# Attention: narrower value matmuls, sums of weights taken apart, evenly spread maxima

**Profile.** How to read it: one execution, slowest core, us unless ns; L and a number is a source line. 1 busy time by engine, 2 the same in 40 slices (tenths; PEclk the granted TensorE clock), 3 DMA queues, 4 the chain that set the end, 5 groups by cost and what they waited for, 6 DMA issues and landing times. The chain is left out here.

```text
span 8015.3 us, 110092 instructions
## 1 busy us (share of the span) xinstructions
PE 7001.9 (87%) x33817; PEld 3051.9 (38%) x33817; DVE 5893.6 (74%) x8779; ACT 4141.7 (52%) x4543; POOL 1473.9 (18%) x824
## 2 busy tenths in 40 slices
PE   4767777777777989999999999999999996999999
PEld 1223222232323434444444444444444442444433
DVE  6999999999994367677777767777676774544444
ACT  3555555555543436666565666656666563333333
POOL 2555565555551000000000000000000000000000
PEclk8888888888888989999999999999999997999999
DMA  2222222212223520100001010000101002111111
GB/s 86 74 69 66 72 69 73 71 66 74 69 71 111 164 79 7 35 6 16 25 7 35 7 35 6 16 25 7 35 6 35 6 13 86 61 59 72 48 72 61
DMA packets 181564, 398.63 MB, mean 50 GB/s; under 512 B 31503, under 2 KB 94759, under 8 KB 178482
## 3 DMA queue, kind: packets, MB, share of 16 engines
q1 hardware_dynamic: 172850, 383.56, 14.8%
q0 software_dynamic: 8192, 8.67, 0.4%
HBM read 314.04 MB, written 78.08 MB: 49 GB/s over the span
## 5 line engine op out<-in xcount | busy, mean ns | idle before, releaser
L1155 ACT ACTIVATE at_ex<-at_ps_s,score_scale 128x1024 f32<-128x1024 f32 x2048 | 2281.8, 1114 | 1531.1 <-PE at_ps_s L1253 1217.9
L1164 DVE TENSOR_REDUCE at_mx<-at_ps_m 128x1 f32<-128x512 f32 x4160 | 2617.7, 684 | 402.6 <-PE at_ps_m L1230 265.3
L1269 PE MATMUL at_ps_o<-at_ex,at_v 128*64 128x512 f32 x8192 | 2148.1, 598 | 23.7 <-issue 23.5
L664 PE MATMUL l_psy<-l_st,l_ident 128*128 128x512 f32 x2064 | 1204.6, 738 | 629.9 <-POOL l_st L590 579.7
L1230 PE MATMUL at_ps_m<-at_k_max,at_q 96*64 96x512 f16 x8320 | 1660.2, 384 | 32.0 <-DVE at_identm L1199 15.5
L1253 PE MATMUL at_ps_s<-at_q,at_k_main 99*64 99x512 f16 x8196 | 1516.5, 381 | 26.7 <-issue 20.3
L590 POOL TENSOR_TENSOR l_st<-l_st,l_bcb 128x1024 f32<-128x1024 f32 x512 | 1203.3, 2350 | 1025.7 <-DVE l_last L482 705.5
L504 DVE TENSOR_TENSOR_SCAN l_st<-l_dec,l_last,l_psd 128x512 f32<-128x512 f32 x1024 | 1248.9, 1258 | 0.5
L664 PEld LDWEIGHTS l_psy<-l_st,l_ident 128*128 128x128 f32 x2064 | 472.2, 238 | 1347.9 <-POOL l_st L590 723.2
L1253 PEld LDWEIGHTS at_ps_s<-at_q,at_k_main 99*64 99x64 f16 x8196 | 513.5, 111 | 904.3 <-issue 759.2
L375 ACT ACTIVATE l_dec<-l_dt,l_neg_a 128x512 f32<-128x512 f32 x1024 | 652.4, 711 | 350.5 <-DVE l_st L504 350.1
(11 more groups left out here) (211 smaller groups left out, 4473.7 us busy)
## 6 DMA issues: line engine op xcount, KB each, us to landing
l_bcb<-bc_rows SPq DMA_DIRECT2D x259, 512.0 KB, 3.7
ex_gb<-gates SPq DMA_DIRECT2D x17, 2048.0 KB, 7.1
at_v<-v_rows SPq DMA_DIRECT2D x36, 512.0 KB, 4.5
v_rows<-qkv_vt SPq DMA_DIRECT2D x64, 256.0 KB, 2.9
at_k_max<-k_parts SPq DMA_DIRECT2D x108, 128.0 KB, 2.7
at_k_main<-k_parts SPq DMA_DIRECT2D x108, 128.0 KB, 2.7
at_q<-q_parts SPq DMA_DIRECT2D x195, 64.0 KB, 2.0
l_xb<-in_x SPq DMA_DIRECT2D x18, 512.0 KB, 6.2
```

The costliest lines, as they stand in the source:

```text
L664: ins = t.matmul(psy[:, m], ident[:], st[:, n % SLOTS, m], start=(n == 0), stop=(n == NS - 1), skip_group_check=True)
L1155: nc.scalar.activation(ex[:, k % EX], ps_s[:, k % 2], ACT.Exp, scale=scale_col).then_inc(ex_ready, 1)
L1164: v.tensor_reduce(mx[:, u // (2 * QT), u % (2 * QT):u % (2 * QT) + 1], ps_m[:, u % BANKS], AX.X, ALU.max)\
L1269: ins = t.matmul(ps_o[s * P // 2:(s + 1) * P // 2], v_sb[:, k, s * 2 * HD:(s + 1) * 2 * HD], ex[:, k % EX, s], start=(k == 0), stop=(k == ...
```

**Timings so far.**

| what | value |
|---|---|
| median of 3 runs | 8008.76 us (8007.3 to 8014.02) |
| the profiled execution, its own time | 8016.99 us |
| its span in the profile | 8015.3 us |
| TensorE matmul busy | 7001.9 us, 87% |
| VectorE busy | 5893.6 us, 74% |
| ScalarE busy | 4141.7 us, 52% |
| GpSimd busy | 1473.9 us, 18% |

**Task.**

```python
t = x.reshape(B_, C_, H_ * W_).transpose(0, 2, 1)        # tokens: 2 x 4096 x 256
t = t + attn(_ln_t(t)); t = t + moe(_ln_t(t))            # 8 experts, best 2 of a token

def attn(x):                                             # d = 32, scale = C ** -0.5
    qkv = (x @ w_qkv.T).reshape(B, N, 3, H, d).transpose(2, 0, 3, 1, 4)
    q, k, v = (qkv[0], qkv[1], qkv[2])
    attn = jnp.einsum('bhnd,bhmd->bhnm', q, k) * scale
    attn = attn - jnp.eye(N) * -1000000000.0
    attn = softmax(attn / temperature[0], axis=-1)
    out = jnp.einsum('bhnm,bhmd->bhnd', attn, v)
    return out.transpose(0, 2, 1, 3).reshape(B, N, C) @ w_proj.T + b_proj
```

**Modification.**

- Values: for each key tile and head, two matmuls (one for each half of the queries, 256 moving columns) with the 32 columns of values alone stand in place of one with 64 stationary and 512 moving columns. The four matmuls of a key tile write to four bands of 32 partitions.
- Sums: GpSimd adds the exponentials of two neighbouring key tiles, and four matmuls with a stationary operand of ones make the sums of that pair. The last two tiles of a turn are summed by TensorE without GpSimd.
- Maxima: two units in every slot in place of three in some, and the stream of units runs 12 slots further ahead, so that a turn works on the maxima of the next turn in its first 20 slots and on those of the turn after it in the last 12.
- The split of the maxima into parts, without its first reduction, moves from VectorE to GpSimd (7 steps, between pairs 9 and 10). The stores of the output move to SyncE, in 8 pieces, during the next turn. There are 8 buffers of exponentials in place of 4, and 4 of queries in place of 2.
- The DRAM tensors of the output and the sums get one more leading row for the first, empty store, and the expert layer reads them from row 1 on.

```diff
+    PAIRS = NKT // 2 - 1
+    EX = 8
+    ES = 5
+    QB = 4
+    LEAD = 12
+    TURN_AT = 10
+    SPLIT = 7
+    EARLY = ES
+    QH = T // 2
+    GROUPS = [(qh, s, slice(HD * (2 * qh + s), HD * (2 * qh + s + 1))) for qh in range(2) for s in range(2)]
...
+            def store_out(turn, go, co):
+                bo, xo = go // HP, go % HP
+                sp.wait_ge(o_copied, turn + 1)
+                for qh, s, rows in GROUPS:
...
         @block.gpsimd
         def _(pool):
+            def split_shift(tau):
...
+                pool.wait_ge(max_final, tau + 1)
+                pool.wait_ge(parts_turned, tau + 1)
+                step(g.tensor_tensor(mrow[:, 1], mrow[:, 0], unit[:], ALU.mult))
...
+                step(g.tensor_tensor(mp[:, 2], mrow[:, 2], mp[:, 1], ALU.subtract))
...
+            def add_pair(turn, i):
+                pair = turn * PAIRS + i
+                pool.wait_ge(ex_ready, turn * NKT + (2 * i + 2))
+                pool.wait_ge(es_used, pair + 1)
+                e = 2 * i % EX
+                g.tensor_tensor(es[:, i % ES], ex[:, e], ex[:, e + 1], ALU.add).then_inc(es_ready, 1)
...
+                    for i in range(PAIRS):
+                        if i == (NKT - LEAD) // 2:
+                            split_shift(gi * KC + c + 1)
+                        add_pair(gi * KC + c, i)
...
         def _(act):
...
-                        act.wait_ge(ex_used, n + 1)
+                        act.wait_ge(v_used, n + 1)
+                        if k % 2 == 0 and k != EX - 2:
+                            i = (k - EX) // 2 if k >= EX else (k + NKT - EX) // 2 - PAIRS
+                            act.wait_ge(es_ready, g * (KC * PAIRS) + (c * PAIRS + i + 1 + EARLY))
...
         def _(dve):
...
+                    for k in range(NKT):
+                        for m in range(2):
+                            u = 2 * (k + LEAD) + m
+                            if u < UNITS:
+                                take_max(turn + 1, (c + 1) % 2, u)
+                            else:
+                                if u - UNITS == TURN_AT:
+                                    copy_parts(turn + 2)
+                                if u == UNITS:
+                                    dve.wait_ge(max_final, turn + 1)
+                                take_max(turn + 2, c % 2, u - UNITS)
+                            if u == UNITS - 1:
+                                last_max(turn + 1, (c + 1) % 2)
+                            if k == 0 and m == 0:
+                                copy_out(turn)
...
         def _(pe):
...
+            def turn_parts(tau):
+
+                wait_bank(tau, TURN_AT)
+                pe.wait_ge(split_steps, SPLIT * (tau + 1))
...
-            def values(turn, n, gen, k, s):
...
-                ins = t.matmul(ps_o[s * P // 2:(s + 1) * P // 2], v_sb[:, k, s * 2 * HD:(s + 1) * 2 * HD],
-                               ex[:, k % EX, s], start=(k == 0), stop=(k == NKT - 1), skip_group_check=True)
...
+            def values(turn, gen, k):
+                pe.wait_ge(ex_ready, turn * NKT + k + 1)
+                if k == 0:
+                    pe.wait_ge(o_copied, turn + 1)
+                if k % PK == 0:
+                    pe.wait_ge(v_loaded[k // PK], 16 * gen)
+                for qh, s, rows in GROUPS:
+                    ins = t.matmul(ps_o[rows, 0:QH], v_sb[:, k, s * 2 * HD:s * 2 * HD + HD],
+                                   ex[:, k % EX, s, qh * QH:(qh + 1) * QH], start=(k == 0), stop=(k == NKT - 1),
+                                   skip_group_check=True)
+                if k < NKT - 2:
+                    ins.then_inc(v_used, 1)
+
+            def sums(turn, i):
+
+                pe.wait_ge(es_ready, turn * PAIRS + (i + 1 + EARLY))
+                for qh, s, rows in GROUPS:
+                    ins = t.matmul(ps_o[rows, QH:T], ones[:], es[:, i % ES, s, qh * QH:(qh + 1) * QH],
+                                   start=False, stop=False, skip_group_check=True)
+                ins.then_inc(es_used, 1)
+
+            def last_sums(k):
+                for qh, s, rows in GROUPS:
+                    ins = t.matmul(ps_o[rows, QH:T], ones[:], ex[:, k % EX, s, qh * QH:(qh + 1) * QH],
+                                   start=False, stop=(k == NKT - 1), skip_group_check=True)
+                ins.then_inc(v_used, 1)
...
                     for k in range(NKT):
-
                         for s in range(2):
                             if k + 1 < NKT:
...
+                        unit(k, 0)
+                        if k > 1:
+                            values(turn, g + 1, k)
+                        unit(k, 1)
+                        if k == 1:
+                            values(turn, g + 1, 0)
+                            values(turn, g + 1, 1)
+                        if k % 2 and k > 1:
+                            sums(turn, (k - 3) // 2)
+                        if k >= NKT - 2:
+                            last_sums(k)
```

More of the change, by code:

```diff
@@ L1033, in attention_layer @@
     identm = sb("identm", [P, P], BF16)
+    ones = sb("ones", [P, HD])
     k_main = sb("k_main", [QR, 2, L], F16)
@@ L1036, in attention_layer @@
     v_sb = sb("v", [P, NKT, 2 * 2 * HD])
-    q_st = [sb(f"q{j}", [QR, 2, T], F16) for j in range(2)]
-    mx = sb("mx", [P, KC, 2 * QT])
-    mrow = sb("mrow", [P, 4, 2 * QT])
+    q_st = [sb(f"q{j}", [QR, 2, T], F16) for j in range(QB)]
+    mx = sb("mx", [P, 2, KC, 2 * QT])
+    mrow = sb("mrow", [P, 3, 2 * QT])
     mp16 = sb("mp16", [P, 2, 2 * QT], F16)
     mp = sb("mp", [P, 3, 2 * QT])
+    unit = sb("unit", [P, 2 * QT])
+    none = sb("none", [P, 2 * QT])
     mpt = sb("mpt", [3 * 2 * QT, P], F16)
     ex = sb("ex", [P, EX, 2, T])
+    es = sb("es", [P, ES, 2, T])
     o_sb = sb("o_sb", [P, T])
@@ L1053, in attention_layer @@
     v_loaded = [sem(f"v_loaded{p}") for p in range(PIECES)]
-    q_loaded = [sem(f"q_loaded{j}") for j in range(2)]
+    q_loaded = [sem(f"q_loaded{j}") for j in range(QB)]
     shift_stored = sem("shift_stored")
-    shift_loaded = [sem(f"shift_loaded{j}") for j in range(2)]
+    shift_loaded = [sem(f"shift_loaded{j}") for j in range(QB)]
     max_scores = sem("max_scores")
     max_taken = sem("max_taken")
+    max_final = sem("max_final")
     split_steps = sem("split_steps")
@@ L1063, in attention_layer, with slot_of @@
     ex_ready = sem("ex_ready")
-    ex_used = sem("ex_used")
+    v_used = sem("v_used")
+    es_ready = sem("es_ready")
+    es_used = sem("es_used")
     o_copied = sem("o_copied")
     o_stored = sem("o_stored")
+    def slot_of(u):
+        return u + (1 if u >= TURN_AT else 0)
     def load_rows(eng, dst, parts, g, order, cols, signal):
@@ L1090, in load_q, with load_shift @@
             def load_q(g, c):
-                load_rows(sp, q_st[c % 2][0:3 * HD], q_parts, g, (0, 0, 1), slice(c * T, (c + 1) * T), q_loaded[c % 2])
-            def load_shift(count, g, c):
-                sp.wait_ge(parts_copied, count)
+                load_rows(sp, q_st[c % QB][0:3 * HD], q_parts, g, (0, 0, 1), slice(c * T, (c + 1) * T), q_loaded[c % QB])
+            def load_shift(turn, g, c):
+                sp.wait_ge(parts_copied, turn + 2)
                 place = shift_parts[ds1(g // HP), c, :, ds1(g % HP)]
@@ L1099, in load_shift @@
                                  mpt[n * 2 * QT:(n + 1) * 2 * QT]).then_inc(shift_stored, 16)
-                sp.wait_ge(shift_stored, 48 * count)
-                sp.dma_start(q_st[c % 2][3 * HD:QR], place.rearrange("a n b s t -> n (a b s) t")).then_inc(shift_loaded[c % 2], 16)
+                sp.wait_ge(shift_stored, 48 * (turn + 1))
+                sp.dma_start(q_st[c % QB][3 * HD:QR], place.rearrange("a n b s t -> n (a b s) t")).then_inc(shift_loaded[c % QB], 16)
+            def store_out(turn, go, co):
+                bo, xo = go // HP, go % HP
+                sp.wait_ge(o_copied, turn + 1)
+                for qh, s, rows in GROUPS:
+                    half = slice(qh * QH, (qh + 1) * QH)
+                    sp.dma_start(o_rows[ds1(go), s, :, co, half].rearrange("o d t -> (o d) t"), o_sb[rows, 0:QH])\
+                        .then_inc(o_stored, 16)
+                    sp.dma_start(sum_rows[ds1(bo), co, ds1(xo), s, half].rearrange("a b t -> (a b) t"),
+                                 o_sb[rows.start:rows.start + 1, QH:T]).then_inc(o_stored, 16)
             load_q(0, 0)
@@ L1105, in _ @@
                 load_kmax(0, p)
+            load_q(0, 1)
             for p in range(PIECES):
                 load_kmain_v(0, p)
-            load_shift(1, 0, 0)
+            load_shift(0, 0, 0)
             with sp.Fori(0, G) as g:
@@ L1112, in _ @@
                     turn = g * KC + c
-                    gn, cn = (g, c + 1) if c + 1 < KC else ((g + 1) % G, 0)
-                    sp.wait_ge(ex_used, EX + NKT * turn)
-                    load_q(gn, cn)
+                    nxt = (g, c + 1) if c + 1 < KC else ((g + 1) % G, 0)
```

(194 more changed lines are left out.)

12 lines of the change are left out of this document (1 added, 11 removed).

**Effect.** The edit cost 3.8% of the run time.

The changed kernel takes 8314.35 us (median of 4 runs, 8314.23 to 8319.47), the kernel before 8008.31 us: a ratio of 1.0382, 95% interval 1.0364 to 1.0400. It is slower by 306 us, where 338 us less was forecast.

What follows compares the result with a forecast made beforehand. TensorE was taken to bound attention. Over 64 turns, 6.5 us saved less 1.5 us lost gives 320 us; plus 30 us idle time, less 16 us for the lead, about 335 us gained: 7670 us, range 7530 to 7830.

Steps and rivals of the forecast that it cites:

- TensorE bounds the attention stage: Attention stage: TensorE sets the pace, busy 3564 of 3650 us at a granted clock of 0.99.
- The 57 us a turn: Attention on TensorE: the length of one of 64 turns before the change, 57 us.
- a group of values costs 0.43 us: Value matmuls on TensorE: four of 32 columns side by side, each with half the moving columns, 0.43 us in place of 0.86.
- The rival way to end slower: Value matmuls: only two of four run at once, sums add 14.6 us a turn, about 8900 us; slower had chance 0.11.
- issuing need not be the limit: TensorE in attention: spacing as short as 0.05 us for a pair says issuing matmuls need not limit.
- 6.5 us less a turn, and about 50 us is left, with waits: TensorE turn: values fall from 27.5 to 13.7 us, sums add 7.3 us; 6.5 us less, about 50 us left.
- The rest of the sum: TensorE turn: 28 us of units and scores, under 1 us of diagonals, about 50 us in all with waits.
- the split on GpSimd would hold the sums: Attention: seven split steps between two pairs hold the sums, and TensorE behind them, for an estimated 1.5 us a turn.
- 2.35 us: Pair sums on GpSimd: about 2.35 us needed for a pair, where two slots give 3.1 us.
- The 16 us for the longer lead: Start of attention: filling the longer lead costs 24 units at 0.65 us, 16 us once.
- The 30 us for more even spreading: Attention: even spreading removes 30 us of the present idle time.

**Why the prediction was wrong.**

The main cause of the loss: TensorE pays 0.24 to 0.25 us whenever it goes from matmuls with 64 stationary columns to matmuls with 32 and back, and the change puts 47 such stretches into each of the 64 turns of attention. That is 47 x 64 x 0.24 = 722 us, and the prediction had no term for it. The change had left scores and maxima in 64 columns. With these too in 32 columns, and nothing else touched, the kernel took 7595.26 us in place of 8314.35 us, 719 us less, and was faster than the kernel before (8006.91 us).

In the changed kernel's trace the loss shows as intervals from start to start: a group of four 32-column value matmuls holds TensorE for 0.57 us where a 64-column matmul follows and for 0.46 us where another 32-column one does, and the 64-column unit ahead of it for 0.31 to 0.33 us in place of 0.22. At these borders the weight load starts together with its matmul; within one width it starts 0.22 us ahead of it, under the matmuls before. The load takes 0.11 us, and one way costs 0.12 to 0.13 us. That the lost overlap is the whole mechanism was not isolated by a run. The busy share does not show it (TensorE was busy 99% of the stage), nor does the granted clock (0.99 before and after). The Trainium skill, on the page TensorEngine Tiling (Array Packing) in the section Tiling Modes, says that changing the tiling mode, and not just the tile, drains TensorE; by that rule a change from the 128x64 to the 128x32 mode costs time at each border, and the trace agrees, with 0.12 us one way and 0.13 us the other.

Point by point:

- That TensorE bounds the attention stage was right; it still does. The 57 us a turn were the stretch of 3650 us divided by 64, but that stretch holds only some 62 turns. A turn was 58.6 us. This did not bear on the direction.
- That a group of values costs 0.43 us if its four 32-column matmuls run side by side was right: 0.44 us among others of 32 columns. The rival way to end slower, only two of four at once with 8900 us, was wrong, although the time did end slower.
- That issuing need not be the limit, by a spacing of 0.05 us seen between two pairs, was right as far as it went: with twice the instructions for scores and maxima, four bands still take 0.21 us. But the rows behind it were pairs of 64 columns among others of 64 columns. None of them had a change of width in it.
- The step that failed is the sum: "6.5 us less a turn, and about 50 us is left, with waits". It added up groups by their own length and had no term for going from one width to the other. That term is 47 x 0.25 = 11.8 us a turn, where the narrower values and sums save 6.4 us (27.5 less 13.8 and 7.3). With it, and the 28 us of units and scores and 1.2 us of diagonals and turning, the turn comes to 62.1 us. Measured are 63.1 us, so 1.0 us is left for waits, against 2.0 us before the change (27.5 + 28 + 1.1 = 56.6 of 58.6 us).
- The rest of the sum was about right. With all matmuls in 32 columns, so with no border between the groups, a turn took 51.9 us where about 50 us was forecast, and the kernel 7595.26 us where 7670 us was.
- That the split on GpSimd would hold the sums, and TensorE behind them, for 1.5 us a turn was wrong. The seven steps take 2.0 us on GpSimd, 0.20 us each, but in the changed kernel no wait of TensorE is put down to GpSimd. Even with all in 32 columns and turns of 51.9 us, the waits for pair sums came to 8.4 us in a stretch of 3100 us, and those for VectorE's maxima to 19.2 us. A pair took 2.36 us, where 2.35 us was taken from the state space layer.
- The 16 us for the longer lead were right: the first turn starts 64.3 us behind the first matmul of attention, before about 48.0 us. With a turn's 4.5 us more, 288 us in all, that makes 304 us, and 306 were measured.
- The 30 us for more even spreading were too small, if anything. With values and sums as before the change and all else of it kept, the kernel took 7960.91 us, 46 us less than before, where 30 less 16 us would be 14. Which of the spread, the split and the moved stores brings it was not separated.

How the loss grows with the borders was measured by changing the order of the matmuls alone. With the pair sums beside the values (31 stretches a turn) the kernel took 8042.06 us; with the values of two tiles and their sum together (16 stretches) it took 7891.42 us, though units then come in fours and wait for VectorE. The other reading, that the short matmuls themselves are dear, fell with a variant that kept as many value matmuls of the same 256 columns but gave them 64 stationary columns, and left the sums apart out since the values carry them: 7960.91 us, 0.87 us a group, and nothing at its borders. The first of these orders gained 0.27 us for each stretch that it removed, somewhat more than the 0.25 us by the intervals: the turn went from 63.1 to 58.9 us, which is 0.26 us a stretch. What makes up the rest stays open; fewer waits for VectorE's maxima are a part that was not isolated.

**What to carry to other kernels.**

Before splitting a matmul into narrower column bands, count the borders to matmuls of another width on TensorE and set their price against the gain: here 11.8 us against 6.4 us a turn. Then either give all matmuls of the loop one width (here 719 us for one line) or put those of one width side by side. Here both ways made the narrower values pay: with 16 stretches a turn the kernel was 1.5% faster than before, with one width 5.2%. In a trace, read the interval from one group's start to the next and compare the same group before different neighbours; busy time hides the border. A weight load that starts together with its matmul is a sign of one, but no proof: a load that waits for another engine can look the same. A spacing measured within one width says nothing on a change of width.

**What the runs showed that was not expected.**

- A change between 64 and 32 stationary columns costs about 0.12 us in one direction and 0.13 us in the other, while a change between float16 with 96 rows and float32 with 128 rows at one width costs nothing that shows (0.22 us for a unit ahead of values in the variant with 64-column values, 0.21 us in the one all in 32). Other widths were not tried.
- Four bands of 32 columns with 512 moving columns each take 0.21 us in float16, no longer than two bands of 64 (0.22 us), at twice the count of matmuls and weight loads.
